# A gated state update computed as h + z (v - h) on VectorE alone, with the stages in another order

### What is the reference?

```python
def step(h, _):
    m_in = jnp.einsum('nm,bmd->bnd', in_matrix, h)
    m_out = jnp.einsum('nm,bmd->bnd', out_matrix, h)
    av = jnp.concatenate([m_in, m_out], axis=-1)
    u3 = h @ u3_w.T + u3_b
    z = jax.nn.sigmoid(av @ w3_w.T + w3_b + u3)
    r = jax.nn.sigmoid(av @ w4_w.T + w4_b + u3)
    hv = jnp.tanh(av @ w5_w.T + w5_b + (r * h @ u5_w.T + u5_b))
    h = (1.0 - z) * h + z * hv
    return (h, None)
...
x = _layernorm(x + _L0_gnn_ref(x, adj, L0_gnn_q, L0_gnn_k, L0_gnn_v), axis=-1)   # attention on the graph
x = _layernorm(x + _L1_gnn_ref(x, adj, ...), axis=-1)   # edge gates and two dense layers
x = _layernorm(x + _L2_gnn_ref(x, adj, ...), axis=-1)   # Chebyshev filter
x = _layernorm(x + _L3_gnn_ref(x, adj, adj, ..., 5), axis=-1)   # five steps as above
```

### Which lines change?

The blend (1 - z) h + z v is written as h + z (v - h). ScalarE's instruction that forms kept and GpSimd's that multiplies it by H are gone, with the semaphore between them. VectorE has a third instruction ahead of its two, h_new - H in place on psA, and the last one adds H in place of kept. The four lists of ORDER are new; of these the diff shows TensorE's, and the others are of the same kind.

```diff
@@ -36,52 +36,52 @@
 
 ORDER = {
     "tensor": """
-        m3.3- t3.0- rh3.2- uh3.3- v3.1- rh3.1- r3.3- m4.0- uh4.0- v3.3- t3.1- t3.2- r4.0- rh3.3- m4.1- v4.0- uh4.1- r4.1- rh4.0-
-        m4.2- uh4.2- v4.1- t4.0- t3.3- r4.2- x0.0 rh4.1- v4.2- m4.3- rh4.2- t4.1- uh4.3- r4.3- x0.1 v4.3- t4.2- query.0 x0.2
-        rh4.3- query.1 scores01.0 t4.3- query.2 x0.3 scores01.1 scores23.0 scores23.1 query.3 scores01.2 mix.0 scores01.3
-        scores23.2 mix.1 scores23.3 mix.2 x1.0 mix.3 x1.1 xh.0 xh.1 gates.0 x1.2 edges.0 gates.1 xh.2 x1.3 edges.1 agg.0 xh.3
-        gates.2 sums1.0 edges.2 gates.3 self.0 agg.1 sums1.1 edges.3 out1.0 agg.2 self.1 sums1.2 agg.3 self.2 out1.1 sums1.3
-        self.3 out1.2 out1.3 x2.1 x2.0 cheb01.1 x2.2 cheb01.0 cheb01.2 x2.3 cheb23.1 cheb23.0 cheb01.3 cheb23.2 cheb23.3 lap1.1
-        lap1.3 lap2.1 lap2.3 x3.0 m0.0 x3.1 uh0.0 m0.1 uh0.1 x3.2 r0.0 m0.2 r0.1 uh0.2 x3.3 v0.0 v0.1 r0.2 rh0.0 m0.3 rh0.1 v0.2
-        uh0.3 r0.3 t0.0 t0.1 rh0.2 v0.3 m1.0 m1.1 t0.2 rh0.3 uh1.1 r1.1 uh1.0 r1.0 v1.1 m1.2 t0.3 rh1.1 v1.0 rh1.0 uh1.2 r1.2
-        t1.1 m1.3 t1.0 v1.2 uh1.3 r1.3 rh1.2 m2.1 v1.3 m2.0 rh1.3 t1.2 uh2.1 uh2.0 r2.0 m2.2 uh2.2 t1.3 r2.1 r2.2 v2.0 rh2.0
-        v2.1 m2.3 rh2.1 t2.0 v2.2 rh2.2 uh2.3 r2.3 m3.0 uh3.0 t2.2 v2.3 r3.0 t2.1 v3.0 rh2.3 m3.2 m3.1 uh3.2 t2.3 r3.2 uh3.1
-        rh3.0 v3.2 r3.1
+        rh2.1- v2.2- t2.0- m2.3- rh2.2- t2.1- m3.0- uh2.3- r2.3- m3.1- v2.3- uh3.0- t2.2- r3.0- rh2.3- v3.0- uh3.1- r3.1- m3.2-
+        t2.3- v3.1- rh3.0- m3.3- uh3.2- r3.2- rh3.1- v3.2- uh3.3- t3.0- r3.3- rh3.2- v3.3- m4.0- t3.1- rh3.3- uh4.0- r4.0- m4.1-
+        v4.0- t3.2- uh4.1- r4.1- rh4.0- m4.2- v4.1- t3.3- t4.0- uh4.2- r4.2- rh4.1- m4.3- x0.0 v4.2- rh4.2- t4.1- uh4.3- r4.3-
+        x0.1 v4.3- t4.2- query.0 rh4.3- x0.2 query.1 scores01.0 scores23.0 t4.3- scores01.1 query.2 x0.3 scores23.1 mix.0
+        query.3 scores01.2 scores01.3 scores23.2 mix.1 scores23.3 x1.0 mix.2 xh.0 x1.1 mix.3 xh.1 gates.0 x1.2 edges.0 gates.1
+        xh.2 edges.1 agg.0 gates.2 x1.3 sums1.0 edges.2 self.0 agg.1 xh.3 out1.0 gates.3 edges.3 agg.2 sums1.1 sums1.2 self.1
+        self.2 agg.3 x2.0 sums1.3 out1.2 self.3 out1.1 cheb01.0 out1.3 cheb23.0 x2.2 cheb01.2 x2.1 cheb23.2 x2.3 cheb01.1
+        cheb01.3 cheb23.1 cheb23.3 lap1.1 lap1.3 lap2.1 lap2.3 x3.0 m0.0 x3.1 uh0.0 r0.0 m0.1 x3.2 v0.0 m0.2 rh0.0 x3.3 uh0.1
+        r0.1 m0.3 v0.1 t0.0 uh0.2 r0.2 rh0.1 v0.2 uh0.3 m1.0 t0.1 r0.3 rh0.2 v0.3 m1.1 uh1.0 uh1.1 r1.0 t0.2 v1.0 rh0.3 m1.2
+        r1.1 rh1.0 t0.3 v1.1 uh1.2 m1.3 r1.2 rh1.1 t1.0 v1.2 uh1.3 r1.3 m2.0 t1.1 v1.3 rh1.2 m2.1 uh2.0 r2.0 t1.2 v2.0 rh1.3
+        m2.2 uh2.1 r2.1 rh2.0 v2.1 t1.3 uh2.2 r2.2
     """,
...
@@ -116,11 +116,11 @@
     + [f"{name}{k}" for k in range(STEPS) for name in ("m", "r", "z", "hv")])}
 VECTOR = {name: n + 1 for n, name in enumerate(
     ["rsum", "elu_low1", "elu1", "self", "elu_low2", "elu2"]
-    + [f"{name}{k}" for k in range(STEPS) for name in ("rh", "update", "h")])}
+    + [f"{name}{k}" for k in range(STEPS) for name in ("rh", "diff", "update", "h")])}
 POOL = {name: n + 1 for n, name in enumerate(
     ["neg_mean0", "var0", "rstd0", "shift0", "bias1", "half_sum1", "edge_sum1", "sum_lo",
      "neg_mean1", "var1", "rstd1", "shift1", "bias2", "neg_mean2", "var2", "rstd2", "shift2"]
-    + [f"{name}{k}" for k in range(STEPS) for name in ("h_lo", "rh_lo", "kept")] + ["neg_mean3", "var3", "rstd3", "shift3"])}
+    + [f"{name}{k}" for k in range(STEPS) for name in ("h_lo", "rh_lo")] + ["neg_mean3", "var3", "rstd3", "shift3"])}
 TURNS, XTS, GTS, NHS, COPIES, PRODUCTS, VECTORS, POOLS = map(len, (TURNED, XT, GT, NH, COPIED, PRODUCT, VECTOR, POOL))
 DS = 129
 DW = 130
@@ -234,7 +234,6 @@
         z_gate = [E[s][:, 1, :] for s in range(SLOTS)]
         h_new = [psA[s][:, :] for s in range(SLOTS)]
         rh = [E[s][:, 3, :] for s in range(SLOTS)]
-        kept = [S[s][:, 1, :] for s in range(SLOTS)]
 
 
         s_adj, s_qk, s_gru, s_cheb, s_small = sem("s_adj"), sem("s_qk"), sem("s_gru"), sem("s_cheb"), sem("s_small")
@@ -260,7 +259,6 @@
         cheb_kept = sems("cheb_kept")
         lap_hi_ready = sems("lap_hi_ready", PAIRS)
         r_done, z_done, hv_done = sems("r_done"), sems("z_done"), sems("hv_done")
-        keep_done = sems("keep_done")
 
         xT_lo_ready, gT_lo_ready, nh_lo_ready = sems("xT_lo_ready"), sems("gT_lo_ready"), sems("nh_lo_ready")
         cheb_lo_ready = sems("cheb_lo_ready")
@@ -393,11 +391,6 @@
                 pool.wait_ge(xT_hi_ready[s], XT_HIS * r + XT_HI[f"rh{k}"])
                 nc.gpsimd.tensor_tensor(xT_lo[s][:, :], rh[s], xT_hi[s][:, :].bitcast(F32), ALU.subtract).then_inc(pool_done[s], 1)
 
-            def stage_v(s, r, k):
-
-                pool.wait_ge(keep_done[s], STEPS * r + k + 1)
-                nc.gpsimd.tensor_tensor(kept[s], kept[s], H[s][:, :], ALU.mult).then_inc(pool_done[s], 1)
-
             stages = {"x1": stage_x1, "edges": stage_edges, "sums1": stage_sums1,
                       "cheb23": stage_cheb23}
             for n in range(NORMS):
@@ -405,7 +398,6 @@
             for k in range(STEPS):
                 stages[f"m{k}"] = lambda s, r, k=k: stage_m(s, r, k)
                 stages[f"rsplit{k}"] = lambda s, r, k=k: stage_rsplit(s, r, k)
-                stages[f"v{k}"] = lambda s, r, k=k: stage_v(s, r, k)
             run("gpsimd", stages, 0, first=True)
             for r in range(1, ROUNDS):
                 run("gpsimd", stages, r)
@@ -543,8 +535,6 @@
             def stage_v(s, r, k):
                 act.wait_ge(product[s], PRODUCTS * r + PRODUCT[f"z{k}"])
                 nc.scalar.activation(z_gate[s], psB[s][:, :], ACT.Tanh, scale=0.5, bias=z_bias[:, :]).then_inc(z_done[s], 1)
-                act.wait_ge(z_done[s], STEPS * r + k + 1)
-                nc.scalar.activation(kept[s], z_gate[s], ACT.Copy, scale=-0.5, bias=0.5).then_inc(keep_done[s], 1)
 
             def stage_rsplit(s, r, k):
                 act.wait_ge(vector_done[s], VECTORS * r + VECTOR[f"rh{k}"])
@@ -812,11 +802,12 @@
 
             def stage_rh(s, r, k):
                 dve.wait_ge(hv_done[s], STEPS * r + k + 1)
+                nc.vector.tensor_tensor(h_new[s], h_new[s], H[s][:, :], ALU.subtract).then_inc(vector_done[s], 1)
+                dve.wait_ge(vector_done[s], VECTORS * r + VECTOR[f"diff{k}"])
                 nc.vector.scalar_tensor_tensor(out=h_new[s], in0=z_gate[s], scalar=1.0, in1=h_new[s],
                                                op0=ALU.add, op1=ALU.mult).then_inc(vector_done[s], 1)
                 dve.wait_ge(vector_done[s], VECTORS * r + VECTOR[f"update{k}"])
-                dve.wait_ge(pool_done[s], POOLS * r + POOL[f"kept{k}"])
-                nc.vector.scalar_tensor_tensor(out=H[s][:, :], in0=h_new[s], scalar=0.5, in1=kept[s],
+                nc.vector.scalar_tensor_tensor(out=H[s][:, :], in0=h_new[s], scalar=0.5, in1=H[s][:, :],
                                                op0=ALU.mult, op1=ALU.add).then_inc(vector_done[s], 1)
 
             def stage_t(s, r, k):

```

More of the change, by code:

```diff
@@ L64 @@
-        split3.3 r4.1
+        rh2.1- rsplit2.2- t2.0- v2.2- split2.0- split1.3- m2.3- t2.1- split2.1- rh2.2- r2.3- m3.0- m3.1- rsplit2.3- v2.3- t2.2-
+        split2.2- r3.0- rh2.3- r3.1- rsplit3.0- v3.0- m3.2- t2.3- split2.3- rh3.0- rsplit3.1- v3.1- m3.3- r3.2- split3.0-
+        rsplit3.2- rh3.1- t3.0- v3.2- r3.3- rh3.2- rsplit3.3- v3.3- split3.1- m4.0- t3.1- rh3.3- split3.2- r4.0- rsplit4.0-
+        m4.1- t3.2- v4.0- r4.1- rh4.0- rsplit4.1- m4.2- split3.3- t3.3- v4.1- r4.2- rh4.1- rsplit4.2- x0.0 m4.3- v4.2- rh4.2-
@@ new lines @@
+        r4.3- rsplit4.3- x0.1 query.0 v4.3- x0.2 rh4.3- query.1 scores01.0 scores23.0 norm3.0- scores01.1 x0.3 scores23.1
+        query.2 norm3.1- query.3 scores01.2 scores01.3 scores23.2 norm0.0 norm3.2- x1.0 scores23.3 norm0.1 xh.0 norm3.3- x1.1
+        norm0.2 xh.1 gates.0 edges.0 x1.2 norm0.3 gates.1 xh.2 edges.1 sums1.0 gates.2 x1.3 edges.2 self.0 xh.3 sums1.1 sums1.2
+        gates.3 edges.3 norm1.0 self.1 self.2 sums1.3 x2.0 self.3 cheb01.0 norm1.2 cheb23.0 x2.2 norm1.1 cheb01.2 norm1.3 x2.1
@@ new lines @@
+        x2.3 cheb01.1 cheb01.3 cheb23.1 cheb23.2 cheb23.3 lap1.1 lap1.3 norm2.0 x3.0 norm2.1 m0.0 x3.1 norm2.2 r0.0 x3.2
+        rsplit0.0 m0.1 norm2.3 v0.0 x3.3 rh0.0 r0.1 m0.2 rsplit0.1 v0.1 t0.0 split0.0 r0.2 rh0.1 rsplit0.2 v0.2 m0.3 m1.0 t0.1
+        r0.3 rh0.2 split0.1 rsplit0.3 v0.3 m1.1 r1.0 t0.2 rh0.3 rsplit1.0 v1.0 split0.2 m1.2 r1.1 t0.3 split0.3 rsplit1.1 rh1.0
+        v1.1 m1.3 r1.2 t1.0 rh1.1 rsplit1.2 r1.3 split1.0 v1.2 m2.0 t1.1 rh1.2 split1.1 rsplit1.3 v1.3 r2.0 t1.2 split1.2
@@ L65 @@
+        rsplit2.0 rh1.3 m2.1 m2.2 r2.1 v2.0 rh2.0 rsplit2.1 v2.1 r2.2 t1.3
     """,
     "vector": """
[L67 to L74, removed]
@@ L75 @@
-        lap_lo.3 lap2.1 spread2.0 spread2.1 lap2.3 x3.0 spread2.2 x3.1 spread2.3 m0.0 x3.2 m0.1 m0.2 r0.0 r0.1 x3.3 r0.2 rh0.0
-        m0.3 rh0.1 t0.0 r0.3 rh0.2 t0.1 m1.1 m1.0 t0.2 r1.1 r1.0 rh0.3 t0.3 m1.2
```

(18 more changed lines are left out.)

### Where does the old version spend its time?

One profiled execution on the slowest core, in us unless ns is written; L12 is line 12 of the kernel. 1 busy time (PEld: TensorE's weight loads), 2 busy tenths in 40 slices (PEclk: granted clock), 3 DMA queues, 4 the chain that ended last, 5 costly groups with the idle time before them and its releaser, 6 DMA issues.

```text
span 1900.2 us, 26991 instructions
## 1 busy us (share of the span) xinstructions
PE 1785.6 (94%) x9515; PEld 1444.5 (76%) x9515; DVE 1334.3 (70%) x3022; ACT 1442.9 (76%) x2913; POOL 1104.3 (58%) x1169
## 2 busy tenths in 40 slices
PE   2999998999989999999998999989999999999997
PEld 2778887778867788678885888858887688877886
DVE  6776577765787657776578766877567766777656
ACT  1867788588875879668896788967879667896777
POOL 2355664466554664746647467465664556745666
PEclk6999999999999999999999999999999999999998
DMA  2000001000010000000000000100001000000000
GB/s 73 23 1 1 1 1 45 1 1 1 7 40 1 1 1 13 33 1 1 1 17 29 1 1 1 45 1 1 1 1 46 1 1 1 1 23 1 1 1 23
DMA packets 13481, 20.97 MB, mean 11 GB/s; under 512 B 2720, under 2 KB 5024, under 8 KB 13216
## 3 DMA queue, kind: packets, MB, share of 16 engines
q1 hardware_dynamic: 10768, 18.68, 2.9%
q10 hardware_dynamic: 2576, 0.53, 0.2%
HBM read 10.82 MB, written 8.39 MB: 10 GB/s over the span
## 4 chain that ended last, share of the span: by engine, by line
PE 77%; ACT 15%; DVE 6%; issue 1%; POOL 1%; DMA 0%; SPq 0%; ACTq 0%; DVEq 0%; POOLq 0%
PE psA L1032 8%; PE psA L1033 7%; PE psA L856 5%; PE psB L861 5%; PE psB L863 5%; PE psB L862 5%; PE psA L959 5%; ACT X L441 4%; PE psA L861 3%; PE psA L863 3%; PE psA L862 3%; ACT E L462 2%; ACT E L459 2%; ACT E L490 2%; PE psA L1067 2%; PE psB L1056 2%
## 5 line engine op out<-in xcount | busy, mean ns | idle before, releaser
L394 POOL TENSOR_TENSOR xT_lo<-E,xT_hi 128x512 fp32r<-128x512 f32 x160 | 206.7, 1292 | 189.1 <-ACT xT_hi L551 189.1
L1032 PE MATMUL psA<-adjT_hi,nh_hi 128*128 128x512 f32 x640 | 256.0, 400 | 7.0 <-DVE nh_lo L658 6.3
L441 ACT ACTIVATE X<-X,shift,rstd 128x128 f32<-128x128 f32 x512 | 212.4, 511 | 64.0 <-POOL shift L365 63.8
L1033 PE MATMUL psA<-adjT_hi,nh_lo 128*128 128x512 f32 x640 | 253.0, 395 | 0.0
L399 POOL TENSOR_TENSOR S<-S,H 128x512 f32<-128x512 f32 x160 | 211.7, 1325 | 65.8 <-ACT S L547 65.0
L389 POOL TENSOR_TENSOR xT_lo<-H,xT_hi 128x512 fp32r<-128x512 f32 x160 | 209.6, 1314 | 54.6 <-ACT xT_hi L559 32.2
L360 POOL TENSOR_TENSOR neg_mean<-zero_cols,mv 128x4 f32<-128x4 f32 x128 | 33.9, 265 | 294.5 <-DVE mv L674 293.6
L658 DVE TENSOR_TENSOR gT_lo<-psA,gT_hi 128x512 fp32r<-128x512 f32 x160 | 109.2, 687 | 111.0 <-ACT gT_hi L537 110.4
L810 DVE SCALAR_TENSOR_TENSOR E<-E,H 128x512 f32<-128x512 f32 x160 | 134.0, 846 | 74.0 <-ACT E L541 73.7
L1032 PEld LDWEIGHTS psA<-adjT_hi,nh_hi 128*128 128x128 f32 x640 | 120.1, 188 | 42.3 <-DVE nh_lo L658 14.1
L541 ACT ACTIVATE E<-psB,r_bias 128x512 f32<-128x512 f32 x160 | 109.2, 689 | 52.4 <-PE psB L863 52.1
(11 more groups left out here) (230 smaller groups left out, 5472.7 us busy)
## 6 DMA issues: line engine op xcount, KB each, us to landing
xin<-in_x SPq DMA_DIRECT2D x32, 256.0 KB, 3.0
out<-X SPq DMA_DIRECT2D x32, 256.0 KB, 2.0
E<-in_adj SPq DMA_DIRECT2D x1, 1024.0 KB, 6.1
E<-in_L_gnn_w_w SPq DMA_DIRECT2D x3, 128.0 KB, 6.7
E<-in_L_gnn_weight SPq DMA_DIRECT2D x1, 192.0 KB, 7.2
E<-in_L_gnn_u_w SPq DMA_DIRECT2D x2, 64.0 KB, 8.1
Wm_sb<-in_L_gnn_Wm ACTq DMA_DIRECT2D x1, 128.0 KB, 7.7
E<-in_L_gnn_q SPq DMA_DIRECT2D x1, 64.0 KB, 5.9
```

Source lines behind the costliest of these rows:

```text
L394: nc.gpsimd.tensor_tensor(xT_lo[s][:, :], rh[s], xT_hi[s][:, :].bitcast(F32), ALU.subtract).then_inc(pool_done[s], 1)
L441: last = nc.scalar.activation(X[s][:, t, :], X[s][:, t, :], ACT.Identity, scale=rstd[s][:, t:t + 1], bias=shift[s][:, t:t + 1])
L1032: nc.tensor.matmul(psA[s][:, :], hi, adjT_hi[:, m, :], start=(m == 0), stop=False)
L1033: last = nc.tensor.matmul(psA[s][:, :], lo, adjT_hi[:, m, :], start=False, stop=(exact and m == TILES - 1))
```

### How long did it take before?

| before | |
|---|---|
| median of 3 runs | 1903.75 us (1902.79 to 1906.18) |
| the profiled execution: time, span | 1901.96 us, 1900.2 us |
| mean granted TensorE clock | 0.986 |
| PE busy | 1785.6 us (94%) |
| PEld busy | 1444.5 us (76%) |
| DVE busy | 1334.3 us (70%) |
| ACT busy | 1442.9 us (76%) |
| POOL busy | 1104.3 us (58%) |
| chain that ended last, by engine | PE 77%, ACT 15%, DVE 6% |

### What did the forecast say?

TensorE was taken to bound the kernel where the update sits, with layer 3 near zero. A net gain of 1 us a round, 8 us in all, less 2 us at the end, gave 1898 us, range 1882 to 1913 us.

### Did it help?

Slower: a run takes 0.56% more time than it did.

The changed kernel took 1914.86 us (median of 4 runs, 1914.45 to 1917.39) beside 1904.94 us for the kernel before (median of 4 runs, one more than in the table of the kernel before): a ratio of 1.0056, 95% interval 1.0039 to 1.0073. It is slower.

The account below looks back on a forecast made before the run.

Parts of the forecast that it names:

- the balance of the order: Layers other than 3, where TensorE waits: the new stage order was expected to net a gain of 1 us a round.
- win 3 us a round: Between 500 and 620 us: perhaps 3 us of TensorE's waits for x1's normalisation and split inputs go.
- 1 us at agg.0: At agg.0, which follows edges closely in the new order: 1 us of the win is taken back.
- 0.5 us each at cheb01.2 and r0.0: cheb01.2 directly follows x2.2, and r0.0 comes one stage sooner after m0.0: about 0.5 us lost at each.
- The wait for x1's normalisation: Between 500 and 620 us: TensorE lost 2.6 us to it; placing x1.3 later should remove part of such waits.
- the update is hidden behind TensorE: Layer 3, TensorE busy 20.00 of 20 us: update costs on other engines stay hidden within the slots' lead; sum near zero.
- The other side: VectorE's fuller queue delays splits, less lead at cheb23.1 and lap1.1: 1 us lost a round, 1912 us; slower given 0.26.
- the last updates would show in the tail: Last steps of the last round, where slots run out: the path to H, about 0.7 us longer, costs 1 to 2 us.
- VectorE's busy time: Over 160 updates: about 110 us more on VectorE from the added instruction, to some 1445 us, under TensorE's 1786.

### Why was the prediction wrong?

**The outcome and its main cause.** The forecast was a gain of 6 us, to 1898 us; the kernel became 10 us slower, 1914.86 us. The main cause is the new order of the stages in layers 1 and 2, between the first edges stage and lap1. There TensorE took 19.4 us more over the eight rounds (12.8 us for the whole span, as layer 3 and attention gained 7.1 us and the rest lost 0.6 us). With the changed kernel's lists kept, and only this stretch of them put back to the old order, the kernel took 1898.56 us, a ratio of 0.9969 to the kernel before.

**The step that failed: the balance of the order.** The forecast read off TensorE's own list that the order would win 3 us a round and give back 2: 1 us at agg.0, which follows the edges closely, and 0.5 us each at cheb01.2 and r0.0. It had the win too large. The wait for x1's normalisation (20.9 us over the run) did fall to 7.6 us, and TensorE came to the first edges stage 1.0 us a round sooner, but its next product, the first of gates.1, then waited 1.10 us for H instead of 0.17 us, and where agg.0 starts it was 0.6 us ahead. What the order gave back was underrated, and it lay at other places: agg.0 and r0.0 had no wait (though r0.0 stands three stages nearer to m0.0, not one), cheb01.2 waited 1.51 us, and xh.2, at which nothing was expected, 1.84 us. The other engines' lists had not been weighed. In the new list of VectorE the four edge instructions of slot 0 stand ahead of slot 2's low part, and they wait for ScalarE's four tanh, which stand ahead of slot 2's high part in ScalarE's list. The changed kernel's timelines of ScalarE, VectorE and TensorE, in this order:

```profile
778.83 2.42 ACT L482 ACTIVATE E<-psB,src_bias 128x512 f32<-128x512 f32 x4 [0.47 <-PE psB L847]
781.12 0.60 ACT L427 CAST xT_hi<-psA 128x512 fp32r<-128x512 f32 x1
...
779.69 2.49 DVE L717 SCALAR_TENSOR_TENSOR E<-E,edge_mask 128x512 f32<-128x512 f32 x4
782.10 0.68 DVE L648 TENSOR_TENSOR xT_lo<-psA,xT_hi 128x512 fp32r<-128x512 f32 x1
...
779.83 0.38 PE L937 MATMUL psB<-Wn1s,H 128*128 128x130 f32 x1 [1.10 <-DVE H L707]
782.83 0.50 PE L852 MATMUL psB<-xT_hi,Wi_hi 128*128 128x512 f32 x1 [1.84 <-DVE xT_lo L648]
```

TensorE stood idle for 1.84 us, on a product whose inputs had been transposed before the edges. This is not one misplaced stage: with slot 2's two split stages put ahead of the edges in both lists, the wait of 1.8 us went and others took its place (1.70 us for ScalarE's copy ahead of edges.1), the stretch was 54.2 us at full clock, and the time 1909.48 us.

**A term that was missing: the clock.** After these waits TensorE's granted clock fell to 0.50, which is 1.2 GHz of its 2.4, for about 3 us and slowed agg.0. Six matmuls into a bank that is overwritten anyway, put into the wait of 1.8 us, kept the clock at 1.00: 1905.26 us, though they do no work. The spans divide so. In the changed kernel the half clock cost 10 us over the eight rounds (the stretch summed to 439.6 us, with the wait filled 429.5 us). The kernel before paid for it too, in four of its eight rounds (53.3 us instead of 51.8, 6 us in all). So the clock's share of the difference is 4 us. The other 15 us in the stretch (429.5 less 8 x 51.77 = 414.2 us) are waits. Beside the same kernel with the old order of the stretch put back (422.1 us, at full clock) the new order costs 17.5 us: 10 us of clock and 7 us of waits. The Trainium skill, page "TensorE: Matmul & The Clock Gate", section "What's actually happening", says that a gate passes either half or all of the pulses according to how busy TensorE has lately been; by that rule, a wait with little work around it can cost more than its own length, and the trace agrees, as the filled wait shows.

**What the old stretch won back.** With it put back, a round at full clock took 229.87 us, no less than the 229.75 us of the kernel before: the 1.0 us won ahead of the first edges stage was lost behind agg.0, where VectorE's edge instruction, which reads two SBUF tiles, took 1101 ns on average instead of 858 and made TensorE wait 0.72 and 0.59 us at two new places. That kernel is ahead of the one before (7.3 us by the medians) because its clock held in all eight rounds of the profile, where the falls cost the kernel before 6 us. It has the wait of 2.6 us near agg.0 as two, of 1.09 and 1.70 us, with products between; whether that is why the clock held was not tested.

**A step that held only because of the new order: the update is hidden behind TensorE.** The forecast said that in layer 3 the cost is near zero, since TensorE is busy in 20 of 20 us. In the changed kernel that is so (from layer 3's first product with U3 to the next edges stage: 154.6 us, before 155.6). But with the new update and the old lists the kernel took 1943.1 us, 37 us more than the kernel before in the same comparison, almost all of it in that part of the rounds: 5.4 us a round. A busy TensorE showed only that the old order just fitted the old update, not how much room it left. Where two slots' updates stand together in VectorE's list, the second H came 4.8 us after the start of the first update instead of 3.3 us. With the third instruction moved behind the write of H, off the path, the kernel still took 1934.76 us, and 3.8 of the 5.4 us a round stayed. So the time that the instruction takes in VectorE's queue seems to cost more than the longer path. The moved instruction was longer (843 ns on average instead of 694), so 3.8 us is too much for the queue; scaled by the lengths, an estimate is 3.1 us. The reordering in layer 3 is what the new update needed; the reordering in layers 1 and 2 is what made the kernel slower.

**The other side, as the forecast named it.** It put 1912 us on fuller queues and less lead at the splits, which was near in size. The splits that came late in layers 1 and 2 were not late because of the third vector instruction, which is in layer 3 alone: with it and all the old lists, TensorE's waits there were as before. That the last updates would show in the tail, with 1 to 2 us, held in kind: from layer 3's first product in the last round to the end it was 129.1 us instead of 128.3.

**What stays open.** Which of the remaining moves in layers 1 and 2 costs most was not separated. With the old update the new lists took 1968.05 us, but GpSimd's product had to be placed anew there, so this number is no clean price of the order.

### What carries over to other kernels?

Where engines walk through fixed lists, a share of 100% on the bounding engine says nothing of the slack behind it: before calling an added instruction hidden, measure in the timeline how long before its consumer the result is ready, where two slots' work on that engine falls together. Weigh a reordering on the lists of all engines, since the one that stalls TensorE may be another's, and put a price on the clock as well as on the wait. A wait that is taken away can come back at a later product, so compare whole rounds, at the same clock. When a change bundles an arithmetic edit with a new schedule, put stretches of the old schedule back one at a time; here the best kernel was the new update with the new order of layer 3 and attention and the old one of layers 1 and 2.

### What did the runs show of the hardware?

**Equal waits, unequal clock.** In the kernel before all eight rounds have the same wait of 2.6 us ahead of agg.0, but the clock fell in only four of them:

```profile
782.00:783.00 1.00, 1.00 (x2) 0.41 (x2) 1.00 (x3) 1.00 (x3) 0.00 (x0) 0.50 0.00 0
...
1012.00:1013.00 1.00, 1.00 (x4) 0.42 (x3) 1.00 (x2) 0.97 (x4) 1.00 (x1) 1.00 0.00 0
```

A fall costs 1.5 us, and 13 runs of that kernel spread from 1901.55 to 1907.23 us, while the kernels whose clock held there in the profile spread less (1897.67 to 1899.03 us with the old stretch put back, 1905.10 to 1906.08 us with the wait filled). The Trainium skill, page "TensorE: Matmul & The Clock Gate", section "What's actually happening", says that the chip's watching runs on its own time, not in step with the kernel, which would make equal waits fall differently; the trace agrees, as the clock fell in rounds 3, 4, 6 and 8 only.

**A VectorE instruction with two SBUF inputs is longer beside GpSimd's.** VectorE's (r + 1) H, which reads two SBUF tiles, took 846 ns on average before and 698 ns after; that is 23 of the 39 us by which VectorE's busy time grew less than 110. With GpSimd's product gone and the old lists kept it took 804 ns, so most of the difference comes from what the new order lets fall together. The edge instruction, which reads two SBUF tiles too, shows the same: four of them took 2.49 us where GpSimd's instruction ended as they began, and 4.09 us with the old stretch put back, where GpSimd's began 0.6 us ahead of them and another ran beside the last. One of the long ones before, next to GpSimd's instruction that began first:

```profile
646.67 1.30 POOL L389 TENSOR_TENSOR xT_lo<-H,xT_hi 128x512 fp32r<-128x512 f32 x1 [0.71 <-ACT xT_hi L559]
...
647.21 1.30 DVE L810 SCALAR_TENSOR_TENSOR E<-E,H 128x512 f32<-128x512 f32 x1 [0.41 <-ACT E L541]
```

The instruction that writes H, with one of its inputs in PSUM, took 691 to 694 ns in all 160 places, busy GpSimd or not. The Trainium skill, page "SBUF — State Buffer", section "SBUF: two separate sides", says that VectorE with two SBUF inputs and GpSimd lock one port pair for a whole instruction; by that rule the later one blocks until the first ends, at 647.97 us here, and then, with 0.69 us of its own, is done by 648.66 us, an estimate near the recorded end at 648.51 us.
